# Expert stage: rows ordered by teams of sixteen experts, one spread of widened routing weights per team, sixteen lead chunks in three banks

## What was changed

- The rows of the routed experts are reordered: a chunk holds 8 rows of each of 16 experts (a team), and eleven chunks share one team. Row p of each of these chunks belongs to the same expert, so one spread of routing weights serves all eleven. The weights are multiplied out to 128 columns (each of 16 repeated 8 times) by `expand`, on VectorE for the first team and on GpSimd for the other three, turned by three float32 matmuls against the identity, and kept in SBUF. The selector matrix, the rounding of the routing weights and their split are gone.
- LEAD goes from 8 to 16; gate and up have three banks each instead of two, and the silu buffer four slots instead of two.
- 18 chunks instead of 10 are split during attention; the others are rounded 2 chunks ahead instead of 4.
- The norm moves into the same block; its scale and shift move from ScalarE to VectorE. The loads of the late weights are issued from this block.
- In the routing some waits between independent steps are left out, and the factor 2.5 is folded into another step.

```diff
@@ window_attention, GpSimd and ScalarE
-            for c in range(SPLIT_EARLY):
+            for c in range(SPLIT_SLOTS):
                 pool.wait_ge(e.s_wh, c + 1)
...
-                if U >= 2 and split < SPLIT_EARLY:
+                while split < SPLIT_SLOTS * (U - 1) // (TS * UNITS - 2):
@@
-LEAD = 8
-SPLIT_AHEAD = 4
-SPLIT_EARLY = 10
-SPLIT_SLOTS = LEAD + 6
+LEAD = 16
+SPLIT_AHEAD = 2
+SPLIT_SLOTS = LEAD + SPLIT_AHEAD
+TEAM = 16
+TEAMS = EXPERTS // TEAM
+TEAM_CHUNKS = TEAM * FF // P
+PER_EXPERT = P // TEAM
+DEEP = 3
@@ window_moe, now window_experts
-        g_ps, u_ps, rb_ps = (ps.banks(k, 2, n) for k in ("g_ps", "u_ps", "rb_ps"))
+        g_ps, u_ps = (ps.banks(k, DEEP, n) for k in ("g_ps", "u_ps"))
+        def team(c):
+            return (c - SHARED_CHUNKS) // TEAM_CHUNKS
+        def expand(engine, k):
+            wide = [WT, WTILES, TEAM, PER_EXPERT]
+            return engine.tensor_tensor(RX[:, k, :, :].rearrange("p t (e j) -> p t e j", j=PER_EXPERT),
+                                        SF[:, :, k * TEAM:(k + 1) * TEAM].unsqueeze(3).broadcast_to(wide),
+                                        WR[:, :].unsqueeze(2).unsqueeze(3).broadcast_to(wide), ALU.mult)
@@ ScalarE
+            def keep_spread(t):
+                act.wait_ge(s_spread, t + 1)
+                nc.scalar.activation(RB[:, t, :], spread_ps, ACT.Copy).then_inc(s_rb, 1)
             for c in range(CHUNKS):
+                if c == LEAD:
+                    keep_spread(0)
                 if c < LEAD:
                     act.wait_ge(s_u, c + 1)
-                    nc.scalar.activation(TP[:, c, :], u_ps[:, c % 2, :], ACT.Copy).then_inc(s_uc, 1)
+                    nc.scalar.activation(TP[:, c, :], u_ps[:, c % DEEP, :], ACT.Copy).then_inc(s_uc, 1)
                 act.wait_ge(s_g, c + 1)
-                if c >= 2:
-                    act.wait_ge(s_t, c - 1)
-                nc.scalar.activation(SG[:, c % 2, :], g_ps[:, c % 2, :], ACT.Silu).then_inc(s_silu, 1)
-                if SPLIT_EARLY <= c + SPLIT_AHEAD < CHUNKS:
+                if c >= SGS:
+                    act.wait_ge(*product_done(c - SGS))
+                nc.scalar.activation(SG[:, c % SGS, :], g_ps[:, c % DEEP, :], ACT.Silu).then_inc(s_silu, 1)
+                if SPLIT_SLOTS <= c + SPLIT_AHEAD < CHUNKS:
                     round_weights(c + SPLIT_AHEAD)
+                if (c - LEAD) % 3 == 0 and 1 <= (c - LEAD) // 3 - 1 < TEAMS:
+                    keep_spread((c - LEAD) // 3 - 1)
@@ GpSimd
-                if c + SPLIT_AHEAD >= SPLIT_EARLY:
-                    rest_of_weights(c + SPLIT_AHEAD)
-            for c in range(max(LEAD + SPLIT_AHEAD, SPLIT_EARLY), CHUNKS):
+            for c in range(SPLIT_SLOTS, CHUNKS):
                 rest_of_weights(c)
+                k = (c - SPLIT_SLOTS) // 2
+                if (c - SPLIT_SLOTS) % 2 == 0 and 1 <= k < TEAMS:
+                    pool.wait_ge(s_route, 1)
+                    expand(nc.gpsimd, k).then_inc(s_wide, 1)
@@ VectorE
-                    nc.vector.tensor_tensor(TP[:, k % RING, :], TP[:, k % RING, :], rb_ps[:, k % 2, :], ALU.mult).then_inc(s_hh, 1)
+                    nc.vector.tensor_tensor(TP[:, k % RING, :], TP[:, k % RING, :], RB[:, team(k), :], ALU.mult).then_inc(s_hh, 1)
@@ TensorE
-                nc.tensor.matmul(rb_ps[:, c % 2, :], e.sel[:, k * P:(k + 1) * P], RT[:, :], start=True, stop=True).then_inc(s_rb, 1)
+            def spread(k):
+                if k == 0:
+                    pe.wait_ge(s_route, 1)
+                else:
+                    pe.wait_ge(s_wide, k)
+                    pe.wait_ge(s_rb, k)
+                for t in range(WTILES):
+                    mm = nc.tensor.matmul(spread_ps[:, t * WT:(t + 1) * WT],
+                                          RX[:, k, t, :], g.ident[0:WT, 0:WT], start=True, stop=True)
+                mm.then_inc(s_spread, 1)
...
-            for c in range(CHUNKS + LEAD + 1):
+            for c in range(LEAD):
+                gate_up(c)
+            for c in range(SHARED_CHUNKS):
+                down(c)
+            spread(0)
+            for c in range(LEAD, CHUNKS + LEAD):
                 if c < CHUNKS:
                     gate_up(c)
...
+                if c >= LEAD + SHARED_CHUNKS:
+                    down(c - LEAD)
+                if (c - LEAD) % 3 == 2 and 1 <= (c - LEAD) // 3 < TEAMS:
+                    spread((c - LEAD) // 3)
```

More of the change, by code:

```diff
@@ L1881, in window_start @@
             sem("m_" + k) for k in ("c", "id", "vec", "silu", "first", "dve", "one"))
-        s_eye, s_d, s_sq, s_ms, s_root, s_inv, s_r, s_ap, s_h = (
-            sem("w0" + k) for k in ("eye", "d", "sq", "ms", "root", "inv", "r", "ap", "h"))
+        s_d, s_sq, s_ms, s_root, s_inv, s_r, s_ap, s_h = (
+            sem("w0" + k) for k in ("d", "sq", "ms", "root", "inv", "r", "ap", "h"))
         block = ctx.enter_context(nc.Block())
@@ L2325, in _ @@
                     split += 1
-            assert split == SPLIT_EARLY
+            assert split == SPLIT_SLOTS
             last = TS * UNITS
@@ L2375, in three_parts, with window_experts @@
     return nc.tensor.matmul(out, high, moving_low, start=False, stop=stop, skip_group_check=True)
-def window_moe(nc, d, g, w, e, m, f):
-    n, RING = WIN, LEAD + 3
+def window_experts(nc, d, g, w, e, m, f):
+    n, RING, SGS = WIN, LEAD + 4, 4
+    at_own = slice(MARGIN, MARGIN + WIN)
     shape = [WT, WTILES, EXPERTS]
@@ L2388, in window_moe @@
         sb, ps, sem = alloc(nc, ctx, "own_")
+        D, XN, SQ = (sb("e" + k, [P, n]) for k in ("D", "XN", "SQ"))
+        ST, R = sb("eST", [WT, WTILES]), sb("eR", [WT, WTILES])
         SC, SF, EQ, LOW = (sb(k, shape) for k in ("SC", "SF", "EQ", "LOW"))
+        RX = sb("RX", [WT, TEAMS, WTILES, P])
         M1, CNT, M2, GM = (sb(k, [WT, WTILES, GROUPS]) for k in ("M1", "CNT", "M2", "GM"))
@@ L2392, in window_moe @@
         T8, WS, WR = sb("T8", [WT, WTILES, 8]), sb("WS", [WT, WTILES]), sb("WR", [WT, WTILES])
-        RH, SP = sb("RH", shape, F32R), sb("SP", [WT, WTILES, 2, EXPERTS])
-        RT = sb("RT", [P, n], F32R)
+        RB = sb("RB", [P, TEAMS, n])
         W_late = sb("W_late", [P, sum(LATE_LOADS), 3, P])
-        SG, TP = sb("SG", [P, 2, n]), sb("TP", [P, RING, n])
+        SG, TP = sb("SG", [P, SGS, n]), sb("TP", [P, RING, n])
         Hh, Hl = sb("Hh", [P, n], F32R), sb("Hl", [P, n], F32R)
-        lr_ps = ps("lr_ps", [P, BANK])
-        lg = lr_ps[0:WT, 0:WTILES * EXPERTS].rearrange("p (t e) -> p t e", t=WTILES)
-        rt = lr_ps[:, WTILES * EXPERTS:WTILES * EXPERTS + n]
-        g_ps, u_ps, rb_ps = (ps.banks(k, 2, n) for k in ("g_ps", "u_ps", "rb_ps"))
[L2402 to L2405, removed]
+        g_ps, u_ps = (ps.banks(k, DEEP, n) for k in ("g_ps", "u_ps"))
+        acc, small = ps("acc", [P, BANK]), ps("e_small_ps", [P, BANK])
+        lg = small[0:WT, 0:WTILES * EXPERTS].rearrange("p (t e) -> p t e", t=WTILES)
+        spread_ps, d_ps, r_ps, ms_ps = small[:, 0:n], g_ps[:, 0, :], g_ps[:, 1, :], small[0:WT, n:n + WTILES]
+        s_x, s_d, s_dc, s_sq, s_ms, s_root, s_inv, s_r, s_xn, s_h, s_high, s_low = (
+            sem("n_" + k) for k in ("x", "d", "dc", "sq", "ms", "root", "inv", "r", "xn", "h", "high", "low"))
+        s_lg, s_sig, s_v, s_route, s_wide, s_spread, s_rb, s_g, s_u, s_uc, s_silu, s_early, s_late, s_hh, s_down = (
+            sem("r_" + k) for k in ("lg", "sig", "v", "route", "wide", "spread", "rb", "g", "u", "uc", "silu", "early", "late", "hh", "down"))
         block = ctx.enter_context(nc.Block())
@@ L2413, in parts, with product_done @@
             return e.WH[:, c % SPLIT_SLOTS, which, :], e.WL[:, c % SPLIT_SLOTS, which, :]
+        def product_done(c):
+            return (s_early, c + 1) if c < LEAD else (s_late, c - LEAD + 1)
+        def team(c):
[5 more added lines that the diff above has]
+                                        WR[:, :].unsqueeze(2).unsqueeze(3).broadcast_to(wide), ALU.mult)
         @block.sync
@@ L2421, in _ @@
         def _(act):
+            nc.scalar.preload_act_table(ACT.Sqrt)
+            act.wait_ge(s_d, 1)
+            nc.scalar.activation(SQ[:, :], d_ps, ACT.Square).then_inc(s_sq, 1)
+            act.wait_ge(s_ms, 1)
+            nc.scalar.activation(ST[:, :], ms_ps, ACT.Sqrt, bias=g.eps5[0:WT]).then_inc(s_root, 1)
+            nc.scalar.preload_act_table(ACT.Sigmoid)
+            act.wait_ge(s_h, 1)
             nc.scalar.activation(Hh[:, :], w.H[:, :], ACT.Copy).then_inc(s_high, 1)
-            nc.scalar.preload_act_table(ACT.Sigmoid)
             act.wait_ge(s_lg, 1)
@@ L2485, in over_group @@
                 return per_group(t).unsqueeze(2).broadcast_to([WT, WTILES * GROUPS, GSIZE])
+            nc.vector.scalar_tensor_tensor(out=w.X[:, :], in0=w.Y[:, at_own], scalar=g.mod[:, 0, 2, 0:1], in1=w.X0[:, at_own],
+                                           op0=ALU.mult, op1=ALU.add).then_inc(s_x, 1)
             for k in range(8 - TOPG):
@@ L2490, in _ @@
                 done += 1
+            dve.wait_ge(s_sq, 1)
```

(78 more changed lines are left out.)

20 lines of the change are left out of this document (4 added, 16 removed).

## What the kernel has to compute

```python
def _route(x, gate_w, gate_bias):
    scores = jax.nn.sigmoid(x @ gate_w.T)
    scores_for_choice = scores + gate_bias[None, :]
    ...  # best 4 of 8 groups by the sum of their top 2, then the top 8 experts in them
    topk_w = topk_w / (jnp.sum(topk_w, axis=-1, keepdims=True) + 1e-20)
    topk_w = topk_w * ROUTED_SCALE                    # 2.5
    return jnp.zeros((T, E)).at[jnp.arange(T)[:, None], topk_idx].add(topk_w)

def _mlp(x, gw, uw, dw):
    return jax.nn.silu(x @ gw.T) * (x @ uw.T) @ dw.T
...
rw = _route(x, gate_w, gate_bias)
expert_out = jax.vmap(lambda gw_, uw_, dw_: _mlp(x, gw_, uw_, dw_))(Wg, Wu, Wd)
out = jnp.einsum('eth,te->th', expert_out, rw) + _mlp(x, Sg, Su, Sd)
...
h = _layernorm(x, axis=-1) * (1 + cb) + sb            # the norm ahead of the experts
x = x + gb * _L0_ffn_ref(h, ...)
```

## The kernel as it stood

| | us |
|---|---|
| time before, median of 3 | 224.27 |
| span of the profiled execution (slowest core, 5) | 222.1 |
| spans of the 8 cores | 217.3 to 222.1 |
| TensorE busy | 190.3 (86%) |
| VectorE busy | 108.5 (49%) |
| ScalarE busy | 94.6 (43%) |
| GpSimd busy | 73.6 (33%) |
| first logit matmul of the expert stage | at 98.47 |
| last operation of the stage (residual) | at 169.0, 0.49 long |

### Its profile

How to read it: one execution, slowest core, us unless ns; L and a number is a source line. 1 busy time by engine, 2 the same in 40 slices (tenths; PEclk the granted TensorE clock), 3 DMA queues, 4 the chain that set the end, 5 groups by cost and what they waited for, 6 DMA issues and landing times. The chain is left out here.

```text
span 222.1 us, 3765 instructions; the slowest of 8 cores (217.3 to 222.1 us)
## 1 busy us (share of the span) xinstructions
PE 190.3 (86%) x1300; PEld 150.0 (68%) x1300; DVE 108.5 (49%) x360; ACT 94.6 (43%) x237; POOL 73.6 (33%) x109
## 2 busy tenths in 40 slices
PE   7998899999699997877669999999997799578950
PEld 3754578687487885746569999999974468555630
DVE  3511688789813244028945665566563143431430
ACT  4124212775713346258625555555403256503620
POOL 0002248679981111004925555555810000000000
PEclk9999955799955559699969999999999758766596
DMA  5999995000000000009991000000000000000000
GB/s 124 306 248 269 320 304 140 0 3 6 0 3 0 0 4 0 0 0 283 302 338 73 3 0 1 3 0 0 0 3 1 0 0 4 0 0 0 0 1 31
DMA packets 6231, 15.39 MB, mean 69 GB/s; under 512 B 2800, under 2 KB 4224, under 8 KB 5696
## 3 DMA queue, kind: packets, MB, share of 16 engines
q1 hardware_dynamic: 5776, 15.01, 22.7%
q10 hardware_dynamic: 432, 0.10, 0.3%
HBM read 14.98 MB, written 0.13 MB: 68 GB/s over the span
## 5 line engine op out<-in xcount | busy, mean ns | idle before, releaser
L2536 DVE TENSOR_TENSOR own_TP<-own_TP,own_rb_ps 128x264 f32<-128x264 f32 x44 | 18.9, 429 | 21.7 <-PE own_rb_ps L2562 21.7
L2441 ACT ACTIVATE own_SG<-own_g_ps 128x264 f32<-128x264 f32 x46 | 18.1, 392 | 23.8 <-PE own_g_ps L2375 23.8
L2452 POOL TENSOR_TENSOR own_eWL<-own_W_late,own_eWH 128x256 fp32r<-128x256 f32 x28 | 20.6, 737 | 15.7 <-ACT own_eWH L2432 15.7
L2373 PE MATMUL own_g_ps<-own_Hh,own_eWH 128*128 128x264 f32 x46 | 21.1, 460 | 2.1 <-ACT own_SG L2441 1.5
L2117 PEld LDWEIGHTS own_qk_bank<-own_wU,own_wqk 128*128 128x128 f32 x96 | 16.1, 250 | 6.6 <-issue 4.9
L2117 PE MATMUL own_qk_bank<-own_wU,own_wqk 128*128 128x128 f32 (+1 forms) x96 | 18.2, 338 | 1.4 <-DVE own_S L2192 0.9
L2569 PE MATMUL own_acc<-own_TP,own_W_late 128*128 128x264 f32 x56 | 17.6, 401 | 0.0
L2542 DVE TENSOR_TENSOR own_TP<-own_SG,own_u_ps 128x264 f32<-128x264 f32 x38 | 16.0, 422 | 1.9 <-PE own_u_ps L2375 1.9
L2310 ACT ACTIVATE own_PR<-own_s_bank,own_NM 128x80 f32<-128x80 f32 x48 | 11.7, 326 | 12.4 <-DVE own_NM L2207 12.4
L2238 POOL TENSOR_TENSOR own_S<-own_S,own_cs 128x256 f32<-128x256 f32 x16 | 13.6, 853 | 4.7 <-DVE own_S L2192 4.7
L2562 PE MATMUL own_rb_ps<-own_RT,own_esel 128*128 128x264 f32 x44 | 14.0, 319 | 0.0
(11 more groups left out here) (267 smaller groups left out, 426.5 us busy)
## 6 DMA issues: line engine op xcount, KB each, us to landing
own_W_late<-in_wm SPq DMA_DIRECT2D x1, 3840.0 KB, 20.3
own_eW<-in_wm SPq DMA_DIRECT2D x2, 768.0 KB, 7.1
own_eW<-in_wm SPq DMA_DIRECT2D x1, 1536.0 KB, 12.9
own_W_late<-in_wm SPq DMA_DIRECT2D x1, 1536.0 KB, 8.7
own_wqk<-in_wqk SPq DMA_DIRECT2D x1, 1024.0 KB, 7.2
own_wc<-in_cws SPq DMA_DIRECT2D x1, 768.0 KB, 12.8
own_wv<-in_wv SPq DMA_DIRECT2D x1, 512.0 KB, 9.2
own_wo<-in_wo SPq DMA_DIRECT2D x1, 512.0 KB, 9.8
```

The source lines that it names most:

```text
L2373: nc.tensor.matmul(out, high, moving_high, start=start, stop=False, skip_group_check=True)
L2441: nc.scalar.activation(SG[:, c % 2, :], g_ps[:, c % 2, :], ACT.Silu).then_inc(s_silu, 1)
L2452: nc.gpsimd.tensor_tensor(e.WL[:, c % SPLIT_SLOTS, :, :], loaded(c, slice(0, 2)), e.WH[:, c % SPLIT_SLOTS, :, :], ALU.subtract).then_inc(e ...
L2536: nc.vector.tensor_tensor(TP[:, k % RING, :], TP[:, k % RING, :], rb_ps[:, k % 2, :], ALU.mult).then_inc(s_hh, 1)
```

## Measured

Run time went up by 2.6%.

| kernel | median, us | range, us | ratio to the kernel before, 95% interval |
|---|---|---|---|
| before (the three runs above and a fourth) | 224.49 | 223.26 to 224.73 | |
| changed | 230.25 | 229.2 to 230.42 | 1.0259 [1.0204, 1.0314] |
| changed, unedited, second measurement | 218.08 | 217.05 to 221.66 | 0.9812 [0.964, 0.9984] |
| changed, unedited, third measurement, another chip than the second | 219.01 | 217.59 to 221.25 | 0.9775 [0.9678, 0.9871] |

The second and third measurements belong to the experiments; they are shown here because the first cannot be read without them. Beside them the kernel before took 225.26 and 223.97 us. The chip of the first measurement is not recorded, so whether it differed from the others is not known; the chips of the second and the third are two different ones. The ratios leave disturbed runs out, so they are not the quotients of the medians.

The account below looks back on a forecast made before the run. Where the change acts, TensorE was taken to bound the kernel. Terms: 2.9 + 7 + 1 + 1 + 0.6 - 4 - 0.5 = 8 to 9 us saved; likeliest 215.6 us, range 212.5 to 219.5.

Parts of the forecast that it names:

- the rival: Steady stretch: chain through ScalarE and GpSimd sets 1.55 us instead of 1.16 for 28 chunks, 226.5 us; slower by over 1%: 0.04.
- The idle time of the lead: Lead: TensorE's waits for the first evicted bank and the routing, and slow lead chunks, nearly go; 7 us saved.
- Selector matmuls and spreads: Steady stretch: removing 44 selector matmuls frees 5.3 us, four spreads at 0.6 us each take 2.4 back; 2.9 saved.
- The two-ahead chain, the refill and the period: After the lead: no slack two chunks ahead; widenings, evictions and refill cost about 3 us, period growth 1; 4 lost.
- The tail: End of the expert stage: the tail's waits for the weighted product return 1 us.
- the other terms: Lead idle time 7, slow pair of chunks 1 and merged norm 0.6 saved; chain 4 and attention roundings 0.5 lost.

## Looking back

### Why the prediction was wrong in its outcome, and what it had right about the work

**The main cause.** The kernel took 230.25 us in its first measurement because the granted clock of TensorE fell to 0.81 within the sixteen lead chunks, 7 to 10.5 us after their start, and stayed at or below that to the end, on four of eight cores of the profiled execution. In the same execution the four cores that kept 1.00 did the expert stage in 70.2 to 70.3 us, those at 0.81 in 78.7 to 80.2 us; before the change it took 75.7 to 77.1. The part behind the stage took 53.2 to 54.1 us on the slowed cores and 48.6 to 52.0 on the others. The same kernel, unedited, measured twice more on two different chips, with the clock at 1.00 in the steady stretch of all profiled cores, took 218.08 and 219.01 us, ratios 0.9812 [0.964, 0.9984] and 0.9775 [0.9678, 0.9871].

The Trainium skill, page "TensorE: Matmul & The Clock Gate", section "Seeing it yourself", describes a peak-current limiter that takes a whole die to 13/16 of full speed, 0.8125, as a third state beside the two levels. The trace agrees on the level, 0.81. It does not agree on the whole die: cores 0 and 1 kept 1.00 where 2 and 3 had 0.81, and 6 and 7 where 4 and 5 had 0.81.

**What stays open.** What made the clock fall. The other three executions of the first measurement have no trace, but most of their cores have spans of 221 to 229 us at mean clocks of 0.73 to 0.81, which fits; the fourth execution of the kernel before, which came with them, took 224.73 us. That points to the changed kernel's load on that chip at that time, but is one execution without a trace. The length of the unbroken lead is not sufficient everywhere: with every lead matmul issued twice, beside the third measurement and on its chip, the clock stayed at 1.00. A pause in the lead and two banks were tried on a chip on which nothing fell in any profile, so they show nothing about prevention.

**The step that failed.** Every term of the sum was priced at a clock of 1.00 after the lead, since the steady stretch before had 1.00. Neither the range (212.5 to 219.5) nor the rival (a two-ahead chain that sets the period at 1.55 us) had a slower clock in it. The clock of 0.81 cost 9.9 us of the stage (80.2 against 70.3 on two cores of one execution): 0.8 in the lead, 1.6 in the next twelve chunks, 4.9 in the rest of the chunks and 2.6 behind them. The period did become 1.57 us, close to the rival's figure, but by luck: TensorE's own work, 1.18 us a chunk at 1.00, comes to an estimated 1.18 / 0.81 = 1.46 at 0.81, and only the rest is the chain.

**The idle time of the lead, forecast 7 us back: right.** There is no wait for the first evicted bank and none for the routing, and at 1.00 the lead chunks run at 0.73 us each. Putting the wait for the routing back alone, after eight chunks, costs 5.9 us of the stage; two banks and two silu slots instead of three and four cost 2.7.

**Selector matmuls and spreads, forecast 2.9 us: right in kind, about 2.0 in size.** Without other hindrance a chunk takes 1.18 us (the spread kept in PSUM) against 1.28, near the 1.16 forecast: 0.10 for each of 44 selector matmuls is 4.4 us. A spread holds up the next matmul by 0.59 us, as forecast, so four take 2.4 back. The forecast split the rest of a chunk wrongly, though its sum stands: the six gate and up matmuls took 0.91 us before (140.39 to 141.30), not 0.72, and the down product 0.25, not 0.44.

**The two-ahead chain, the refill and the period, forecast 4 us lost: nearly right in size, wrong about what would use it up.** The forecast took GpSimd's 0.74 us for its subtraction as given. The change also moved the routing weights from PSUM to SBUF, and VectorE's product then has two operands in SBUF. When it starts with GpSimd's subtraction, one of the two is held: at 1.00 VectorE starts 0.01 us ahead and keeps its 0.43, and GpSimd takes 1.01 us instead of 0.74; at 0.81 GpSimd starts 0.04 us ahead and keeps 0.74, and VectorE takes 0.99. This makes the period 1.26 us at 1.00 instead of 1.18, 1.2 us more in the last 17 chunks. In the twelve chunks behind the lead, where GpSimd also widens the routing weights, single products take up to 1.60 us, and some 2.5 us are lost. With the weights read from PSUM the 44 products took 0.42 to 0.43 us, those twelve chunks 14.3 us instead of 18.6 (1.8 of the difference are spreads that come later there), the stage 65.8 and the kernel 215.48 us; that kernel also does without four copies on ScalarE, which the runs do not part from the rest. With four chunks ahead, a lead of fourteen and the product left in SBUF the period was 1.19, the stage 67.0 and the kernel 216.26 us, against a stage of 70.3 for the change as it is; 2.7 of these 3.3 us lie behind the last chunk's gate matmul.

The Trainium skill, page "SBUF — State Buffer", section "SBUF: two separate sides", says that a VectorE operation with two SBUF inputs and a GpSimd operation that reads SBUF exclude each other on a shared pair of ports for the whole instruction. The trace agrees that the one that starts second is held and the other is not; it is held a little less than by the whole other instruction, at 1.01 and 0.99 us, where 0.43 + 0.74 is 1.17.

**The tail, forecast 1 us back: wrong.** From the last chunk's first gate matmul to the residual took 7.9 us before and 11.2 after. With sixteen chunks ahead, eight more down products are left for that end, which by themselves take 0.25 us each, 2.0 together; so some 1.3 us are lost instead of 1 gained. The first weighted products meet GpSimd's convolution taps of the next stage (4.44 us), and down products start 1.15 us apart meanwhile; the later ones go at VectorE's pace, 4.27 us for nine, while its products take 0.43 us each. The meeting is the smaller part: with the weights in PSUM that end still took 10.9 us, a spread included.

**Sum.** At a clock of 1.00 the stage gave back 76.4 (the median of the eight cores) - 70.3 = 6.1 us, where the forecast had 8.5. The tail fell 2.3 us short of its term and the selector term 0.9; the other terms together gave 0.8 more than forecast. The kernel took 218.1 to 219.0 us where 215.6 was forecast. That this lies in the forecast's range is in part because misses of both signs offset each other. That the kernel with the weights in PSUM took 215.5 us is a coincidence, since it is another kernel.

### What to carry to other kernels

Read the granted clock of each core before explaining a loss: when cores of one execution split into 70.3 and 80 us for the same instructions, the order of the instructions alone is not the reason, and an unedited repeat on another chip should come before any variant. When a change moves an operand of a VectorE product from PSUM to SBUF, look at what GpSimd does at that moment. Where that is a link of a chain without slack, leave the operand in PSUM or work further ahead; each alone brought the period back to 1.18 or 1.19 us here. And count what a longer lead leaves for the end: its down products ran at the pace of VectorE's products, not of TensorE.

### What the runs showed of the hardware that was not expected

- A third granted clock, 0.81, that began inside a fully busy stretch and was never exceeded afterwards, on cores 2 to 5 but not on 0, 1, 6 and 7. The cores of a die did not go together. On the four cores it began 106.8 to 107.7 us into the span, while their leads began between 97.1 and 99.5: the fall lay closer together in the span than in the lead.
- Which of the two engines is held in the collision went by a start difference of some hundredths of a us (GpSimd 0.04 us ahead at 0.81, VectorE 0.01 us ahead at 1.00): VectorE's product had a median of 0.98 us on the slowed cores and 0.43 on the others, with the same instructions.
- Twenty-three microseconds of unbroken gate and up matmuls at 1.00, on all eight cores at once, brought no fall on the chip that ran them.
